# The last mixture's logits taken from the normalized input, its input prepared a chunk further ahead, its gates turned by the transfer

## The edit

The raw input's transposes are gone. The logits are now a product of the transposed normalized input with the router weights; VectorE multiplies it by sigma, the square root of the variance, and adds the mean times the column sums of the router weights, and the bias. The column sums come from one matmul with a matrix of ones at the start (`sums`). ScalarE copies the transposed normalized input twice from one bank, for logits and experts. Statistics and normalizing of chunk n + 1 move to the last expert of chunk n - 1, its transposes (`head_xh`) to the first expert of the chunk before it, and `head_low` with them. The gates are no longer transposed by the matmul engine: GpSimd writes them by expert, and the transfer to DRAM is one of 4-byte pieces that puts the tokens in a row. The list of steps `AT` loses the entries turn and gates. The declarations of the tiles and semaphores are left out below.

```diff
...
                              d["w2"][m].rearrange("(t p) m -> p t m", p=P)).then_inc(raw_in[m % 2], 16)
 
             def gates_out(n):
-                sp.wait_ge(gT_ready, n + 1)
-                sp.dma_start(gd[n % 2], gT[:, n % 2, :]).then_inc(gd_written, 16)
+
+                sp.wait_ge(comb_ready, n + 1)
+                sp.dma_start(gd[n % 2].rearrange("e (j p) -> p (e j)", p=P), comb[:, :, :].rearrange("p e j -> p (e j)"),
+                             allow_slow_non_contiguous=True).then_inc(gd_written, 16)
 
             def gate_in(n, e):
                 g = n * E + e
...
 
             def route_weigh(n):
                 pool.wait_ge(tanh_ready, n + 1)
-                after(pool, g_transposed, n)
+                after(pool, gd_written, 16 * n)
                 ts = nc.gpsimd.tensor_scalar
                 link(ts(wa[:, :], th[:, :], 0.5, 0.5, ALU.mult, ALU.add))
                 link(ts(wb[:, :], th[:, :], -0.5, 0.5, ALU.mult, ALU.add))
                 link(tt(wk[:, 0, :, :], k1[:, :, :], col(wa[:, :]), ALU.mult))
                 link(tt(wk[:, 1, :, :], k2[:, :, :], col(wb[:, :]), ALU.mult))
-                tt(comb[:, :, :], wk[:, 0, :, :], wk[:, 1, :, :], ALU.add).then_inc(comb_ready, 1)
+                tt(comb[:, :, :].rearrange("p e j -> p j e"), wk[:, 0, :, :], wk[:, 1, :, :], ALU.add).then_inc(comb_ready, 1)
 
             def add_expert(g):
                 k, e = g // E, g % E
...
                     g = k * E + e
                     if g > 1 and (g - 2) % E > 0:
                         add_expert(g - 2)
-                    if e == 0 and not post and head(n):
-                        normalize(n)
+                    if g == 0 and head(1):
+                        normalize(1)
                     if e == AT["weigh"] and head(n):
                         route_weigh(n)
+                    if e == 3 and head(n + 1):
+                        normalize(n + 1)
                     if prepares(k) and e >= 2:
                         split_expert(folded(k) - 1, W1 if e == 2 else W2)
                     if k > 0:
...
         @block.scalar
         def _(act):
             def head_x(n):
-                act.wait_ge(x_transposed, n + 1)
+                act.wait_ge(xh_transposed, n + 1)
                 after(act, logits_full, n)
-                nc.scalar.activation(xT[:, :], psH[:, :], ACT.Copy).then_inc(xT_ready, 1)
-                if post:
-                    act.wait_ge(x_transposed, n + 1)
-                    high_part(n, psH)
+                nc.scalar.activation(xT[:, :], psZ[:, :], ACT.Copy).then_inc(xT_ready, 1)
 
             def high_part(n, bank):
                 after(act, r_full, FT * E * (n - 1))
...
                 nc.scalar.activation(psR[:, f, :], psR[:, f, :], GELU, bias=bias).then_inc(h_ready, 1)
 
             head_x(0)
-            if not post:
-                head_xh(0)
+            head_xh(0)
             act.wait_ge(c_in, 16 * n_c)
             if post:
                 head_tanh(0)
...
                     gelus(g, 0)
                     if g == 0 and not post:
                         head_tanh(0)
-                    if e == 3 and head(n) and not post:
-                        head_xh(n)
+                    if e == 1 and head(n):
+                        head_x(n)
                     if e == AT["tanh"] and head(n):
                         head_tanh(n)
                     gelus(g, 1)
-                    if e == AT["xT"] and head(n):
-                        head_x(n)
+                    if e == 1 and head(n):
+                        head_xh(n)
                     gelus(g, 2)
                     gelus(g, 3)
 
...
                 if post:
                     nc.vector.tensor_copy(lg[:, :, :], full).then_inc(lg_ready, 1)
                 else:
-                    l = layer(n)
-                    nc.vector.tensor_tensor(lg[:, :, :], full,
-                                            rb[:, l * E:l * E + E].unsqueeze(1).to_broadcast([P, CB, E]),
-                                            ALU.add).then_inc(lg_ready, 1)
+
+                    mine_l = slice(E * layer(n), E * layer(n) + E)
+                    dve.wait_ge(xh_ready, n + 1)
+                    link(nc.vector.tensor_tensor(sigma[:, :], veps[:, :], rstd[:, :], ALU.mult))
+                    link(nc.vector.tensor_tensor(lm[:, :, :], mv[:, :, 0:1].to_broadcast([P, CB, E]), row(cs[:, mine_l]),
+                                                 ALU.mult))
+                    link(nc.vector.tensor_tensor(lm[:, :, :], lm[:, :, :], row(rb[:, mine_l]), ALU.add))
+                    link(nc.vector.tensor_tensor(lg[:, :, :], full, col(sigma[:, :]), ALU.mult))
+                    nc.vector.tensor_tensor(lg[:, :, :], lg[:, :, :], lm[:, :, :], ALU.add).then_inc(lg_ready, 1)
 
             def route_pick(n):
                 dve.wait_ge(lg_ready, n + 1)
...
                     link(nc.vector.tensor_reduce(r1[:, :], t1[:, :, :], AX.X, ALU.max))
                     link(nc.vector.tensor_tensor(mask[:, :, :], t1[:, :, :], col(r1[:, :]), ALU.is_equal))
                 nc.vector.tensor_tensor(gap[:, :], m1[:, :], m2[:, :], ALU.subtract).then_inc(gap_ready, 1)
-
-            def head_gT(n):
-                dve.wait_ge(g_transposed, n + 1)
-                after(dve, gd_written, 16 * (n - 1))
-                nc.vector.tensor_copy(gT[:, n % 2, :], psH[0:E, :]).then_inc(gT_ready, 1)
 
             def hidden_low(g, f):
                 dve.wait_ge(h_ready, FT * g + f + 1)
...
                                                  ALU.subtract, ALU.mult)
                 mm.then_inc(zn_ready, 1)
 
-            if not post:
-                head_stats(0)
+            head_stats(0)
+            nc.vector.memset(ones[:, :], 1.0).then_inc(ones_ready, 1)
             dve.wait_ge(c_in, 16 * n_c)
             split_weights(0)
             if not post:
                 whole_bias(0, psH)
             head_low(0)
+            dve.wait_ge(cs_full, 1)
+            nc.vector.tensor_copy(cs[:, :], psH[:, 0:L * E]).then_inc(cs_ready, 1)
             head_logits(0)
             route_pick(0)
             split_weights(1)
-            if post:
-                head_gT(0)
-            else:
+            if not post:
                 whole_bias(1, psZ)
             for k in range(K):
                 n = k + 1
...
                     if e == AT["pick"] and head(n):
                         head_logits(n)
                         route_pick(n)
-                    if g == 0 and not post:
-                        head_gT(0)
-                    if e == AT["gates"] and (head(n) if post else head(k)):
-                        head_gT(n if post else k)
                     hidden_low(g, 1)
-                    if e == 3 and head(n) and not post:
-                        head_low(n)
-                    if e == 0 and head(n) and not post:
-                        head_stats(n)
+                    if g == 0 and head(1):
+                        head_stats(1)
+                    if e == 3 and head(n + 1):
+                        head_stats(n + 1)
                     if e == 3 and post and k > 0:
                         finish_norm(k - 1)
+                    if e == 1 and head(n):
+                        head_low(n)
                     hidden_low(g, 2)
                     if e == 0 and k > 0 and prepares(k - 1):
                         whole_bias(folded(k - 1) - 1, psZ)
...
 
         @block.tensor
         def _(pe):
-            def head_x(n):
-
-                after(pe, gT_ready, n)
-                for j in range(CB):
-                    mm = nc.tensor.transpose(psH[:, P * j:P * j + P], H[:, CB * (n % NCH) + j, :], ident[:, :])
-                mm.then_inc(x_transposed, 1)
+            def sums():
+
+                pe.wait_ge(ones_ready, 1)
+                nc.tensor.matmul(psH[:, 0:L * E], ones[:, :], rw[:, :], start=True, stop=True).then_inc(cs_full, 1)
+                pe.wait_ge(cs_ready, 1)
 
             def head_logits(n):
                 l = layer(n)
                 pe.wait_ge(xT_ready, n + 1)
+
+                after(pe, lg_ready, n)
                 if post:
                     pe.wait_ge(xhi_ready, n + 1)
                     pe.wait_ge(xlo_ready, n + 1)
...
 
             def head_xh(n):
                 pe.wait_ge(xh_ready, n + 1)
-                after(pe, z_read, n - 1)
+                after(pe, z_read, n - 2)
+                if n > 1:
+                    pe.wait_ge(b1_ready, folded(n - 2))
                 for j in range(CB):
                     mm = nc.tensor.transpose(psZ[:, P * j:P * j + P], z[:, j, :], ident[:, :])
                 mm.then_inc(xh_transposed, 1)
-
-            def head_gates(n):
-                pe.wait_ge(comb_ready, n + 1)
-                for j in range(CB):
-                    mm = nc.tensor.transpose(psH[0:E, P * j:P * j + P], comb[:, j, :], ident[:, :])
-                mm.then_inc(g_transposed, 1)
 
             def bias_fold(m, bank):
 
...
 
             def back(k):
```

(56 more changed lines are left out.)

## The computation

```python
def _moe_layer(x, rw, rb, g, b, w1, b1, w2, b2):
    logits = jnp.einsum('bsh,he->bse', x, rw) + rb
    probs = jax.nn.softmax(logits, axis=-1)
    vals, idx = jax.lax.top_k(probs, K)
    vals = vals / vals.sum(axis=-1, keepdims=True)
    mu = x.mean(axis=-1, keepdims=True)
    xc = x - mu
    xhat = xc * jax.lax.rsqrt((xc * xc).mean(axis=-1, keepdims=True) + EPS)
    xe = xhat[None] * g[:, None, None, :] + b[:, None, None, :]
    h = jax.nn.gelu(jnp.einsum('ebsh,ehf->ebsf', xe, w1) + b1[:, None, None, :], approximate=False)
    y = jnp.einsum('ebsf,efh->ebsh', h, w2) + b2[:, None, None, :]
    expert_out = x[None] + y
    comb = jnp.einsum('bsk,bske->bse', vals, jax.nn.one_hot(idx, E, dtype=x.dtype))
    return jnp.einsum('bse,ebsh->bsh', comb, expert_out)
...
for l in range(L):
    x = _moe_layer(x, router_w[l], router_b[l], ln_g[l], ln_b[l], w1[l], b1[l], w2[l], b2[l])
```

## The kernel as it stood

| what | value |
|---|---|
| median of 3 runs | 2054.8 us |
| the profiled execution's own time | 2058.55 us |
| its span | 2056.8 us |
| PE busy over the span | 1828.9 us (89%) |
| DVE, ACT, POOL busy over the span | 1347.0, 1322.7, 929.6 us |
| last mixture | about 1224 to 2057 us of the span |
| one steady chunk (between the same rows of two chunks) | 24.85 us |
| in two steady chunks (1934.17 to 1983.88 us): PE, ACT, DVE, POOL busy | 49.71, 41.14, 36.57, 18.91 of 49.71 us |
| granted clock of PE in them | 1.00 |
| load of the gates, `m_gs<-m_gd`, issue to landing | 3.5 us, median of 128 |

### Profiler output for the unedited kernel

One profiled execution on the slowest core, in us unless ns is written; L12 is line 12 of the kernel. 1 busy time (PEld: TensorE's weight loads), 2 busy tenths in 40 slices (PEclk: granted clock), 3 DMA queues, 4 the chain that ended last, 5 costly groups with the idle time before them and its releaser, 6 DMA issues. The chain is left out here.

```text
span 2056.8 us, 42242 instructions
## 1 busy us (share of the span) xinstructions
PE 1828.9 (89%) x14688; PEld 1323.5 (64%) x14688; DVE 1347.0 (65%) x3708; ACT 1322.7 (64%) x2553; POOL 929.6 (45%) x1162
## 2 busy tenths in 40 slices
PE   6999999699999339952989969999999999999998
PEld 3555555366656238841555647888888888888886
DVE  3878777345665427753687747777777777777775
ACT  2666666245555138841566647778877888888886
POOL 4666444144476710007777524543454345433332
PEclk9999999779999669985798979999999999999999
DMA  4444210000000137731111012211221122111121
GB/s 121 141 146 140 74 62 25 23 2 2 3 17 19 38 140 240 243 121 28 27 27 29 4 25 81 62 42 42 62 63 42 42 62 62 42 42 42 55 59 52
DMA packets 82593, 131.22 MB, mean 64 GB/s; under 512 B 13392, under 2 KB 39376, under 8 KB 79440
## 3 DMA queue, kind: packets, MB, share of 16 engines
q1 hardware_dynamic: 78288, 120.13, 18.7%
q0 software_dynamic: 4096, 8.40, 1.4%
HBM read 88.91 MB, written 39.62 MB: 62 GB/s over the span
## 5 line engine op out<-in xcount | busy, mean ns | idle before, releaser
L1512 DVE TENSOR_TENSOR m_hp<-m_psR,m_hp 128x512 fp32r<-128x512 f32 x512 | 346.1, 686 | 206.8 <-ACT m_psR L1408 203.1
L1407 ACT ACTIVATE m_hp<-m_psR,m_b1f 128x512 fp32r<-128x512 f32 x512 | 355.3, 694 | 148.6 <-PE m_psR L1651 137.9
L1408 ACT ACTIVATE m_psR<-m_psR,m_b1f 128x512 f32<-128x512 f32 x512 | 338.0, 660 | 0.0
L663 DVE TENSOR_REDUCE xa_M<-xa_psA 128x4 f32<-128x480 f32 x384 | 234.0, 651 | 105.9 <-PE xa_psA L894 102.4
L547 ACT ACTIVATE xa_E<-xa_psB 120x512 f32<-120x512 f32 x384 | 208.4, 594 | 138.1 <-PE xa_psB L933 138.1
L1318 POOL TENSOR_TENSOR m_yT<-m_yT,m_yg 128x512 f32<-128x512 f32 x96 | 124.2, 1294 | 326.0 <-DVE m_yg L1525 326.0
L894 PE MATMUL xa_psA<-xa_Kbd,xa_QK 32*128 32x480 f32 x768 | 234.3, 658 | 14.9 <-POOL xa_Kbd L455 10.3
L924 PE MATMUL xa_psB<-xa_Qbd,xa_QK 32*120 32x512 f32 x768 | 229.4, 660 | 0.1
L1649 PE MATMUL m_psR<-m_xe,m_ws 128*128 128x512 f32 x512 | 212.7, 415 | 0.0
L1651 PE MATMUL m_psR<-m_xe,m_ws 128*128 128x512 f32 x512 | 203.7, 398 | 0.0
L1650 PE MATMUL m_psR<-m_xe,m_ws 128*128 128x512 f32 x512 | 202.4, 395 | 0.0
(11 more groups left out here) (269 smaller groups left out, 4259.8 us busy)
## 6 DMA issues: line engine op xcount, KB each, us to landing
m_gs<-m_gd SPq DMA_DIRECT2D x128, 256.0 KB, 3.5
m_ws<-parts SPq DMA_DIRECT2D x23, 1028.0 KB, 6.0
rows<-xa_blank SPq DMA_DIRECT2D x71, 256.0 KB, 3.5
parts<-xa_parts SPq DMA_DIRECT2D x16, 512.0 KB, 3.0
m_raw<-in_m_w SPq DMA_DIRECT2D x32, 256.0 KB, 4.1
m_xin<-rows SPq DMA_DIRECT2D x23, 256.0 KB, 2.7
rows<-m_yr SPq DMA_DIRECT2D x23, 256.0 KB, 2.2
xa_raw<-in_m_w SPq DMA_DIRECT2D x16, 256.0 KB, 3.7
```

The costliest lines, as they stand in the source:

```text
L663: nc.vector.tensor_reduce(M[:, rnd // 2, 4 * r:4 * r + 4], psA[:, a, 0:4 * S].rearrange("t (j s) -> t j s", j=4), AX.X, ALU.max, negate=Tr ...
L1407: nc.scalar.activation(hp[:, g % 2, HI, f, :], psR[:, f, :], GELU, bias=bias)
L1408: nc.scalar.activation(psR[:, f, :], psR[:, f, :], GELU, bias=bias).then_inc(h_ready, 1)
L1512: nc.vector.tensor_tensor(hp[:, g % 2, LO, f, :], psR[:, f, :], hp[:, g % 2, HI, f, :], ALU.subtract).then_inc(hlo_ready, 1)
```

## On the chip

New time over old: 1.0152, so slower.

The changed kernel takes 2085.8 us (median of 3 runs, 2083.1 to 2089.9) against 2054.8 us: ratio 1.0152, 95% interval 1.0113 to 1.0191. It is slower by about 31 us.

The account below looks back on a forecast made before the run. The matmul engine was taken as the bound, never waiting once under way, so removed instructions pay in full: 2054.8 - 28 + 3 + 16, about 2046 us, 8 times in 10 between 2033 and 2066.

Parts of the forecast that it names:

- a store of up to 9 us fits, barely: Gates' store to DRAM: about 13 us from gates' sum to first use, 3.5 of them the broadcast load; no cost.
- The rule: Gates' store: it costs nothing if its landing and the 3.5 us broadcast load fit into about 13 us.
- The nearest transfer: Row used to size the gates' store: 1024 pieces of 32 bytes, landed in 8.9 us beside other traffic.
- The strongest way to end slower: Gates' store takes 11 us or more, gates 2 us late, 31 times 1 to 2 us, about 2085 us; slower: 0.24.
- The transposes: Matmul engine, each chunk: two sets of four removed, 0.45 us each; over 31 chunks 28 us off.
- VectorE's longer pick: Four extra small VectorE operations in its fullest step: some tenths of a microsecond in a few chunks, 3 us in all.
- The start: Chunk 1's normalized input, wanted earlier, waits for GpSimd: matmul engine stands some 15 us; net 16 us lost once.
- the slow part: Matmul engine after the pause at the start: first matmuls at the slow pitch of 0.43, some 2 us more.

Follow-up runs that it names:

- wide pieces: Changed kernel with the gates' 8 KB stored in 128 pieces of 64 bytes instead of 2048 of 4, tokens getting each other's gates: 2047.8 us, ratio 0.996.

## Review

### Why the prediction was wrong

The forecast was 2046 us, faster, by this sum: 28 us off for the transposes, 3 us on for VectorE, 16 us on once at the start, and nothing for a store of the gates that fits into its time. Measured were 2085.8 us, slower.

- **The main cause, and the step that failed: "a store of up to 9 us fits, barely", by which the store was put at nothing.** The store of the gates to DRAM, now 2048 pieces of 4 bytes, lands 11.4 us after its issue. With the 3.4 us of the broadcast load behind it that is 14.8 us in a place that has 13.0. So VectorE stood 40.9 us in 31 waits for the gates, and the matmul engine behind it. With the same bytes in 128 pieces of 64 bytes, and nothing else changed, the store landed in 1.4 us, a chunk took 24.57 instead of 25.58 us, the last mixture 31.1 us less, and the kernel 0.996 of the time before instead of 1.0152. The rule was right, as a store of 1024 pieces of 8 bytes landed in 4.5 us and fitted; its size was not. The nearest transfer, 1024 pieces of 32 bytes landing in 8.9 us, had been taken as a bound. It has half as many pieces, goes from DRAM to DRAM, and was no price of pieces at all: for the first 7 of its 8.9 us the DMA engines worked on other transfers, and its own pieces passed within 1.1 us behind them.
- **The strongest way to end slower is what happened.** It was named as a store of 11 us or more, gates 2 us late, about 2085 us, and had been held the less likely one on that bound. The waits of VectorE were 0.3 to 2.5 us, 1.3 on average, and cost the matmul engine 1.0 us a chunk.
- **The transposes: right.** Each set was priced at 0.45 us of the matmul engine. Taking away only the gates' set, in the old order, brought 0.44 us a chunk; with both sets gone and the store out of the way, most steady chunks gained 0.82.
- **VectorE's longer pick: 3 us forecast, and about that.** With the wide pieces most steady chunks take 0.82 us less than before, not 0.90, and the last five 0.64 less, while the weight loads wait 0.22 and 0.41 us for VectorE. The 17 such chunks of the 29 that were measured lose 2.4 us so.
- **A term that the sum did not have.** In the other twelve of the 29 chunks, those that also split weights, 0.4 us of the 0.90 are lost, 4.9 us in all. Some 3.5 of them lie ahead of the transposes of the next input, which start 0.52 us after the matmul before them instead of 0.23; the change lets them wait for the folded biases. That these are the cause was not tested by a run.
- **The start: right.** The matmul engine was to stand some 15 us ahead of chunk 1's transposes and lose 16 us in all. It stood 15.50 us, for GpSimd's normalizing. With the wide pieces the last mixture is 4.0 us shorter than before, of which 29 chunks give 18.9, so start and end cost 14.9. Normalizing chunk 1 ahead of the splitting took 8.6 us of it back in the profile; the timed ratios, 0.996 and 0.9945, do not resolve that. Behind the pause the granted clock was 0.58 over 3.6 us (part of it at 1.2 GHz, pitch 0.43 us), then 1.00 (2.4 GHz, pitch 0.23); the slow part cost about 1.4 us, not 2.
- **The sum with the store taken out** was -28 + 3 + 16 = -9 us. The last mixture with wide pieces is 4.0 us shorter than before (825.3 against 829.3 us), and the ratio of 0.996 is 8 us of the kernel (3 to 13). The 31.1 us between that last mixture and the changed kernel's are the store's.

The rest of the change was no gain without the transfer: with the gates turned by the matmul engine again the kernel took 1.0102 of the time before. There a chunk takes as long as before (25.28 against 25.22 us) and the loss at the start stays. The part that slowed the whole kernel, the transfer that turns the gates, is a gain when done alone in the old order (0.9962), as its gates were late there by 10.2 us in all and not by 40.9, and VectorE had time to spare for that.

The Trainium skill, DMA: Bandwidth & Descriptors, Rules for kernel authors, states that a strided last dimension becomes one descriptor for each element. The trace agrees: the queue has 65,792 packets more, 2056 for each of the 32 stores, where the old store wrote 4 rows. The same page of the Trainium skill, Specifications, states that transfers under 512 bytes are done by reading, modifying and writing; what that costs is not seen by itself here, as 128 pieces of 64 bytes landed in 1.4 us.

### What to carry to other kernels

Before a transfer takes over a transposition, write down two numbers: from the issue to the first use where nobody waits, and the landing for that very number and size of pieces. A transfer with fewer pieces is no bound, and a row's landing may be time that it spent behind other transfers: look at what the DMA engines moved meanwhile. Then ask what the engine that will wait has to spare behind the wait: in the new order 0.67 us of lateness was free in most chunks and none in the last ones, in the old one 1.90 us once. Do not add up waits of weight loads as lost time; compare the length of chunks of the same kind. And when a result is wanted two steps earlier, read the start of the program too, where its producer may still have other work in front of it.

### What the runs showed of the hardware

- The same 8 KB to DRAM landed in 1.4 us as 128 pieces, 4.5 us as 1024 and 11.4 us as 2048 (11.0 and 10.9 in two other kernels with that store). The DMA engines' busy time does not show why such a store is slow: the 2064 packets of one store of 2048 pieces took 0.37 of the 16 engines' time over 2.5 us, about 7 ns each, and then the engines were at 0.00 for the 8.9 us until the next transfer could be issued. What passes in these 8.9 us no trace here tells.
- The broadcast load behind the slow store took 3.7 us against 3.4 behind the fast one.
- Code that is the same in all kernels reached the last mixture between 1219 and 1233 us, and the kernel before ran between 2049.5 and 2065.2 us in 25 executions.
